# One-core transformer layer: attention queries and keys held as three 16-bit parts in DRAM rows, and probabilities weighted in two groups per unit

**Trace summary.** How to read it: one execution, slowest core, us unless ns; L and a number is a source line. 1 busy time by engine, 2 the same in 40 slices (tenths; PEclk the granted TensorE clock), 3 DMA queues, 4 the chain that set the end, 5 groups by cost and what they waited for, 6 DMA issues and landing times. The chain is left out here.

```text
span 699.1 us, 15667 instructions
## 1 busy us (share of the span) xinstructions
PE 584.3 (84%) x4085; PEld 411.1 (59%) x4086; DVE 499.2 (71%) x1492; ACT 444.8 (64%) x802; POOL 357.6 (51%) x580
## 2 busy tenths in 40 slices
PE   3778999999999999999865671369999999999930
PEld 2443555555555555555464561358888888888820
DVE  6977888788888888888117898948766666666627
ACT  2662888888888888887721684635555555555534
POOL 6120666666666666665517300046677777666420
PEclk9995999999999999999986555669999999999975
DMA  5100122222222222222287940011111111111149
GB/s 162 29 3 23 51 78 82 78 81 79 81 79 80 80 79 79 78 78 79 75 220 201 338 137 1 0 31 47 46 46 46 44 46 43 47 46 46 39 115 260
DMA packets 52885, 56.84 MB, mean 81 GB/s; under 512 B 8576, under 2 KB 34560, under 8 KB 52848
## 3 DMA queue, kind: packets, MB, share of 16 engines
q1 hardware_dynamic: 46144, 43.80, 22.1%
q0 software_dynamic: 4640, 9.38, 4.9%
q10 hardware_dynamic: 2064, 3.21, 1.8%
HBM read 24.97 MB, written 17.50 MB: 61 GB/s over the span
## 5 line engine op out<-in xcount | busy, mean ns | idle before, releaser
L451 DVE CUSTOM_DVE_ANT_0 b_unused<-b_max_ps,above 128x512 f32<-128x512 f32 (+2 forms) x384 | 186.0, 512 | 55.5 <-PE b_max_ps L478 50.3
L642 POOL TENSOR_SCALAR_AFFINE_SELECT b_probs<-b_probs 128x256 f32<-128x256 f32 (+1 forms) x320 | 109.3, 361 | 124.9 <-ACT b_probs L592 91.2
L592 ACT ACTIVATE b_probs<-b_ab_ps 128x1024 f32<-128x1024 f32 x128 | 131.1, 1027 | 25.0 <-PE b_ab_ps L506 22.9
L478 PE MATMUL b_max_ps<-k_bf,q_own 128*128 (+4 forms) x512 | 131.9, 314 | 6.4 <-DVE b_row_max L451 4.3
L1254 POOL DMA_INDIRECT d_h<-h_rows,src x71 | 69.0, 971 | 88.6 <-POOLq L675 66.2
L506 PE MATMUL b_ab_ps<-q_pack,b_k_own 128*128 128x512 f32 (+2 forms) x384 | 97.0, 361 | 0.6 <-ACT b_probs L592 0.6
L536 PE MATMUL b_o_ps<-b_probs,v_aug 128*32 128x512 f32 (+3 forms) x1024 | 95.5, 447 | 1.2 <-POOL b_probs L642 1.1
L1260 POOL DMA_INDIRECT y_rows<-d_y,dst x71 | 70.1, 988 | 46.8 <-DVE d_y L1428 43.2
L478 PEld LDWEIGHTS b_max_ps<-k_bf,q_own 128*128 128x128 bf16 x512 | 42.6, 98 | 83.9 <-DVE b_row_max L451 71.5
L1414 DVE TENSOR_TENSOR d_g<-d_silu,d_ps 128x512 f32<-128x512 f32 x71 | 48.8, 688 | 45.6 <-ACT d_silu L1363 28.7
L506 PEld LDWEIGHTS b_ab_ps<-q_pack,b_k_own 128*128 128x128 f32 x384 | 69.2, 194 | 13.4 <-issue 2.2
(11 more groups left out here) (213 smaller groups left out, 1111.3 us busy)
## 6 DMA issues: line engine op xcount, KB each, us to landing
sums<-out_T SPq DMA_DIRECT2D x32, 256.0 KB, 2.0
k_pack<-k_hi SPq DMA_DIRECT2D x64, 64.0 KB, 2.0
q_pack<-q_hi SPq DMA_DIRECT2D x64, 64.0 KB
w_lo<-in_w_T SPq DMA_DIRECT2D x4, 1024.0 KB, 9.3
a_x<-in_x SPq DMA_DIRECT2D x4, 512.0 KB, 8.6
q_own<-q_bf SPq DMA_DIRECT2D x128, 8.0 KB
k_pack<-k_lo SPq DMA_DIRECT2D x32, 64.0 KB, 1.9
q_pack<-q_lo SPq DMA_DIRECT2D x32, 64.0 KB
```

Of the source, the lines that this page charges most:

```text
L451: last = nc.vector.tensor_tensor_reduce(unused[:, at, c:c + n], max_ps[at][:, c:c + n], above[:, L - n:L], 1.0, -LOWEST, ALU.add, ALU.max, ...
L478: last = nc.tensor.matmul(bank[:, c:c + 128 * (i + 1)], q_own[:, gv, j, i * 128:(i + 1) * 128], k_bf[:, bass.ds(bv * L, 128 * (i + 1))], s ...
L592: nc.scalar.activation(probs[:, g % 2, j // 2, 1024 * (j % 2):1024 * (j % 2 + 1)], ab_ps[:, 1024 * (j % 2):1024 * (j % 2 + 1)], ACT.Exp, s ...
L642: nc.gpsimd.affine_select(out=p, in_=p, pattern=pattern, compare_op=ALU.is_ge, fill=0.0, base=0, channel_multiplier=-1).then_inc(masked, 1)
```

**Starting point.**

- time, median of 3: 698.86 us
- profiled execution, its own time: 700.99 us
- profiled execution, span: 699.1 us
- mean granted TensorE clock: 0.899 of full speed
- busy share PE / DVE / ACT / POOL: 84% / 71% / 64% / 51%
- projection stage ends, first fill of attention: about 49.5 us
- HBM read / written: 24.97 MB / 17.50 MB

**Task.**

```python
mod = (silu(c) @ wmod).reshape(8, 6, 1, -1)          # sa, ca, ga, sb, cb, gb
h = layernorm(x) * (1 + ca) + sa                     # x: 8 x 512 x 128
q, k, v = split(h @ W_qkv + b_qkv)                   # 16 heads of 8
scores = q @ k.T / sqrt(8), causal; attn = softmax(scores)
x = x + ga * ((attn @ v) @ W_out + b_out)
h = layernorm(x) * (1 + cb) + sb
x = x + gb * mixture(h)                              # 8 experts, two per token, silu(h w1) * (h w3) @ w2
```

**Modification.** Queries and keys are split into three bfloat16 parts (hi, mid, lo) in the projection stage. Every batch's parts are stored to DRAM as rows, six combinations of parts for keys and queries (48 rows per head), and loaded from there as packs that already hold each head's own rows; one more row of each pack holds the maxima or ones. The masks and mask products of `own_keys` go. The same packs serve the fills and the exact scores. The four transposes of the maxima become one, and the values are weighted as `w0 w1` and `w2 w3`.

```diff
+PIECES = 6
+KROWS = PIECES * DK
+QROWS = KROWS + 1
-def load_own_queries(sp, keep, b, g): ...    (4 transfers)
-def load_pack(sp, keep, b, g): ...           (6 transfers)
+def load_packs(sp, keep, b, g):
+    cols, landed = bass.ds(b * L, L), keep["packs_in"][g]
+    for odd in range(2):
+        start, heads = QROWS * odd, slice(HG * g + odd, HG * (g + 1), 2)
+        sp.dma_start(keep["k_own"][start:start + KROWS, g, odd:HG:2, :], keep["k_rows"][:, heads, cols]).then_inc(landed, 16)
+        sp.dma_start(keep["q_pack"][start:start + QROWS, g, :, :], keep["q_rows"][:, heads, cols]).then_inc(landed, 16)
+STORED_EARLY, STORES = 3, 6
+def store_pieces(sp, keep, b):
+    cols, done = slice(b * L, (b + 1) * L), keep["stored"][min(b, 2)]
+    pairs = ((slice(0, 1), slice(1, 3)), (slice(1, 2), slice(1, 3)), (slice(0, 3, 2), slice(0, 2)))
+    for n, both in enumerate(pairs):
+        for which, rows in enumerate((keep["k_rows"], keep["q_rows"][0:KROWS])):
+            slots = rows.rearrange("(s r) h t -> (r h) s t", r=DK)
+            sp.dma_start(slots[:, 2 * n:2 * n + 2, cols],
+                         keep["pieces"][:, which, both[which], cols].broadcast_to([128, 2, L])).then_inc(done, 16)
...
 # projection, ScalarE, per batch
-                nc.scalar.activation(k_bf[:, cols], k_hi[:, cols], ACT.Copy)
+                for which in range(2):
+                    act.wait_ge(rest_done, 2 * b + which + 1)
+                    nc.scalar.activation(mid[which][:, cols], rest[:, par, which, :], ACT.Copy).then_inc(mid_done, 1)
 # projection, VectorE, per batch, beside the two operations that were there
+            def low_parts(b):
+                for which in range(2):
+                    dve.wait_ge(mid_done, 2 * b + which + 1)
+                    nc.vector.tensor_tensor(lo[which][:, b * L:(b + 1) * L], rest[:, b % 2, which, :],
+                                            mid[which][:, b * L:(b + 1) * L], ALU.subtract).then_inc(lo_done, 1)
...
+            for b in range(STORED_EARLY):
+                sp.wait_ge(lo_done, 2 * b + 2)
+                store_pieces(sp, keep, b)
+                if b == 1:
+                    sp.wait_ge(rows_in, 48)
+                    sp.wait_ge(keep["stored"][0], 16 * STORES)
+                    for g in range(G):
+                        load_packs(sp, keep, 0, g)
...
 # attention
-SLOT_ORDER = "a0 f t f a1 f w0 f c0 c1 f w1 f a2 f w2 f a3 f w3 f c2 c3".split()
+SLOT_ORDER = "a0 f a1 f t w0 w1 f f c0 c1 f a2 f f w2 w3 f a3 f c2 c3 f".split()
...
+            store_pieces(sp, keep, STORED_EARLY)
             sp.wait_ge(neg_done, 1)
             load_max(0)
...
+                if ahead(u, 3) and not first(u, 1):
+                    sp.wait_ge(c_done, u * 2)
+                    load_packs(sp, keep, *where(b, g, 3))
...
+                if first(u, NB - 1 - STORED_EARLY):
+                    store_pieces(sp, keep, STORED_EARLY + 1 + u)
...
-                    last = nc.tensor.matmul(ab_ps[:, at:at + n], k_own[:, par, j, kt * 128:(kt + 1) * 128],
-                                            q_pack[:, par, L - n:L], start=True, stop=True)
+                    last = nc.tensor.matmul(ab_ps[:, at:at + n], k_own[:, g, j, kt * 128:(kt + 1) * 128],
+                                            q_pack[:, g, j // 2, L - n:L], start=True, stop=True)
...
-                for i in range(TB):
-                    last = nc.tensor.transpose(c_ps[0:HG, i * 128:(i + 1) * 128], row_max[:, par, i, :], ident[:])
+                nc.tensor.transpose(c_ps[0:HG * TB, 0:128], row_max[:, par, :, :, :].rearrange("p a b i -> p (a b i)"), ident[:])\
...
-                nc.scalar.activation(neg_max[:, par, :].bitcast(F32R), c_ps[0:HG, :], ACT.Copy, scale=-1.0).then_inc(neg_done, 1)
+                nc.scalar.activation(neg_max[:, par, :], c_ps[0:HG * TB, 0:128], ACT.Copy, scale=-1.0).then_inc(neg_done, 1)
-            def own_keys(b, g, u): ...           (ScalarE, two products per unit)
-            def own_keys(b, g): ...              (GpSimd, two products per unit)
+            k_own = [128, G, HG, L] BF16, q_pack = [128, G, 2, L] BF16   (k_own was [128, 2, HG, L] F32R)
```

More of the change, by code:

```diff
@@ L87, in qkv_phase @@
         csil = sb("csil", [128, NB])
-        q_hi, q_lo, k_hi, k_lo = (keep[n] for n in ("q_hi", "q_lo", "k_hi", "k_lo"))
-        q_bf, k_bf, v_all = keep["q_bf"], keep["k_bf"], keep["v_all"]
+        v_all = keep["v_all"]
+        hi, mid, lo = ([keep["pieces"][:, which, at, :] for which, at in places]
+                       for places in (((0, 0), (1, 1)), ((0, 1), (1, 2)), ((0, 2), (1, 0))))
+        rest, wqk, wqk_done = sb("rest", [128, 2, 2, L]), sb("wqk", [128, 2, D]), sem("wqk_done")
         x = sb("x", [128, NT, D])
@@ L99, in qkv_phase @@
         sign, mag = sb("sign", [128, NB]), sb("mag", [128, NB])
-        x_in = [sem(f"x_in{i}") for i in range(NB // 2)]
+        x_in = [sem(f"x_in{i}") for i in range(3)]
         w_in, c_in = sem("w_in"), sem("c_in")
@@ L108, in qkv_phase @@
         q_done, k_done, v_done = sem("q_done"), sem("k_done"), sem("v_done")
-        hi_done, lo_done = sem("hi_done"), sem("lo_done")
-        set_in, zeroed, packs_set, q_bf_done = sem("set_in"), sem("zeroed"), sem("packs_set"), sem("q_bf_done")
-        one_rows = sb("one_rows", [128, 1])
+        hi_done, rest_done, mid_done, lo_done = sem("hi_done"), sem("rest_done"), sem("mid_done"), sem("lo_done")
+        set_in, rows_set = sem("set_in"), sem("rows_set")
+        rows_in = sem("rows_in")
+        one_rows = sb("one_rows", [G * HG // 2, L], BF16)
         block = ctx.enter_context(nc.Block())
@@ L117, in _ @@
             v_aug = keep["v_aug"]
-            pool.dma_start(keep["head_mask"][:], io["head_mask"]).then_inc(set_in, 16)
-            pool.dma_start(one_rows[:], io["one_rows"]).then_inc(set_in, 16)
             pool.dma_start(keep["above"][:, L - 128:L], io["above"]).then_inc(set_in, 16)
-            nc.gpsimd.memset(keep["q_own"][:].bitcast(F32), 0.0)
-            nc.gpsimd.memset(keep["q_pack"][:].bitcast(F32), 0.0)
+            nc.gpsimd.memset(keep["q_pack"][:].rearrange("p g j n -> p (g j n)").bitcast(F32), 0.0).then_inc(rows_set, 1)
+            nc.gpsimd.memset(one_rows[:], 1.0).then_inc(rows_set, 1)
             for part, value in ((slice(0, DK), 0.0), (slice(DK, 2 * DK), 1.0), (slice(2 * DK, 32), 0.0)):
                 nc.gpsimd.memset(v_aug[:, :, :, :, part].rearrange("p a t j d -> p (a t j) d"), value)
[L125 to L130, removed]
             nc.gpsimd.memset(keep["above"][:, 0:L - 128], 0.0)
+            pool.wait_ge(w_in, 48)
+            nc.gpsimd.tensor_copy(wqk[:].rearrange("c w (r h) -> c w r h", r=DK),
+                                  wqkv[:, 0:2 * D].rearrange("c (w h r) -> c w r h", w=2, r=DK)).then_inc(wqk_done, 1)
+            pool.wait_ge(set_in, 16)
             nc.gpsimd.tensor_copy(keep["above_bf"][:], keep["above"][:, L - 128:L])
-            pool.wait_ge(w_in, 48)
             nc.gpsimd.tensor_copy(keep["ident_bf"][:], ident[:])
-            with pool.Fori(0, NB) as b:
-                pool.wait_ge(hi_done, b * 2 + 1)
-                nc.gpsimd.tensor_copy(q_bf[:, bass.ds(b * L, L)], q_hi[:, bass.ds(b * L, L)]).then_inc(q_bf_done, 1)
         @block.sync
@@ L142, in _ @@
                 tiles = slice(2 * TB * i, 2 * TB * (i + 1))
[L143 to L150, removed]
+                if i == 1:
+                    sp.wait_ge(c_in, 32)
+                sp.dma_start(x[:, tiles, :], io["x"][:, tiles, :]).then_inc(x_in[min(i, 2)], 16)
+            sp.wait_ge(rows_set, 3)
+            sp.dma_start(keep["q_rows"][KROWS, :, :], keep["q_pack"][0:H, :, :, :]).then_inc(rows_in, 16)
+            for odd in range(2):
+                row = QROWS * odd + KROWS
+                sp.dma_start(keep["k_own"][row:row + 1, :, odd:HG:2, :], one_rows[:]).then_inc(rows_in, 16)
+            for b in range(STORED_EARLY):
[6 more added lines that the diff above has]
+                        load_packs(sp, keep, 0, g)
         @block.scalar
@@ L156, in _ @@
             act.dma_start(wqkv[:], io["wqkv"]).then_inc(w_in, 16)
-            act.dma_start(bias_qk[:], io["bias_qk"]).then_inc(w_in, 16)
+            act.dma_start(bias_qk[:], io["bias_qk"].rearrange("(h r) w -> r h w", r=DK)).then_inc(w_in, 16)
             act.dma_start(ident[:], io["ident"]).then_inc(w_in, 16)
@@ L182, in _ @@
                 par, cols = b % 2, slice(b * L, (b + 1) * L)
[L183 to L188, removed]
+                for which, (done, acc) in enumerate(((k_done, k_ps), (q_done, q_ps))):
+                    act.wait_ge(done, b + 1)
+                    nc.scalar.activation(hi[which][:, cols], acc[par][:], ACT.Identity,
+                                         bias=bias_qk[:, 1 - which:2 - which]).then_inc(hi_done, 1)
                 if b in (1, 3):
@@ L210, in statistics @@
                 tiles = slice(2 * TB * i, 2 * TB * (i + 1))
-                dve.wait_ge(x_in[i], 16)
```

(110 more changed lines are left out.)

9 lines of the change are left out of this document (1 added, 8 removed).

**Predicted.** The prediction took attention to be bounded by the two-bank ping-pong of TensorE and VectorE, with VectorE's 7.05 us per unit as floor. It summed 27 - 9 (projection) - 4 (stores) = 14 us saved: 685 us, range 668 to 698 us.

**Outcome.** New time over old: 0.9905, so faster.

The changed kernel takes 692.29 us (median of 4, 691.86 to 692.79), the kernel before 699.0 us beside it: a ratio of 0.9905, 95% interval 0.9888 to 0.9922, or 6.7 us less. The forecast was 685 us, 14 us less. The profiled execution took 692.79 us; its span is 691.0 us at a mean granted clock of 0.899, as before. The two profiled executions lie 8.1 us apart in span and not 6.7: the one of the kernel before took 700.99 us, 2 us more than its median.

The account below looks back on a forecast made before the run.

Parts of the forecast that it names:

- 0.88 us less in some 31 units, 27 us: Attention loop: a unit was to fall from 8.78 us to 7.9 us, saving 27 us over some 31 units.
- TensorE waiting for VectorE 23.8 us of 100: Attention loop: neither VectorE nor ScalarE is full; two fill banks ping-pong, TensorE waiting for VectorE 23.8 us of 100.
- the floor: Attention loop: VectorE's busy time, 7.05 us per unit, left unchanged by the change, as the least a unit could take.
- smaller gaps around the weighting groups: Attention, TensorE: half of the gaps around weighting groups was to go; no separate size given.
- the longer piece: Attention: `w0 w1` in one piece outlasts VectorE's queued work, so a unit takes 7.9 us, not the 7.05 us floor.
- leave the loop: Attention, ScalarE: losing 1.32 us of products and about 0.3 us of negation, it falls to about 5.7 us per unit.
- The projection was to cost 9 us: Projection stage, VectorE-bound: two more subtractions per batch cost 10 us, idle time hides one or two, leaving 9 us.
- The stores were to cost 4 us: First attention units: five batches' stores, at least 5.5 us each, stand ahead of the maxima's small transfers; 4 us lost.
- The term of the work: Projection stage: two more VectorE subtractions per batch, near 0.7 us each, 16 x 0.65 = 10 us in all.
- grouped weighting starving VectorE: Attention: a unit still takes 8.4 us, 12 us gained, projection and stores cost 20 us: 707 us; chance of slower 0.09.

**Why the prediction was wrong: the direction held, the gain was half.**

The main cause of the measured 6.7 us is that two parts of the change pull against each other. The 16-bit parts alone, with TensorE's order of before and the weighting still in four groups, bring the time to 680.84 us, a ratio of 0.9733 and 19.5 us less than the kernel before beside it (700.38 us). The new order, with the weighting in two groups, then costs 11.4 us (692.29 us). That makes 8.1 us and not 6.7 because the kernel before took 699.0 us beside the changed one. The new order costs without the parts too: put alone into the kernel before, it raised the time from 700.38 to 706.97 us. At least 6.9 of the 11.4 us are the grouping's: with one fill moved in between the two weighting groups of each pair, and nothing else, the changed kernel took 685.39 us. What the rest of the new order costs was not tried apart.

*The step that failed: "0.88 us less in some 31 units, 27 us".* A unit of attention went from 8.80 to 8.62 us, and 28 units gave 4.9 us. Four things were wrong in it.

- *TensorE was taken for an engine that waits.* The forecast saw TensorE waiting for VectorE 23.8 us of 100, and took VectorE's work, 7.05 us per unit, as the floor. But those 23.8 us are waits of weight loads, which stand beside matmuls still under way: the rows of the matmuls themselves cover 8.72 of a unit's 8.80 us. TensorE's own work, which the forecast never added up, was the length of a unit. A run bears this out: with three of the four transposes left out of the kernel before (0.60 us of TensorE's work become 0.27) a unit fell by 0.29 us, in the first five units, in which the key packs came in time. By these rows the change took 0.84 us of work off TensorE in a unit (8.72 to 7.88), but its idle time grew from 0.08 to 0.74 us. With the parts and the order of before it works 7.87 and stands idle 0.35 us. So the new order took no work off these rows and added 0.39 us of idle time to a unit. The ends of matmuls are modelled in the profile, and the changed kernel with a fill moved in between shows 8.11 us of work for the same matmuls; what is work and what idle is therefore known to some 0.2 us only.
- *The grouping was booked as half a gain.* The forecast counted smaller gaps around the weighting groups as a saving of TensorE's and saw in the longer piece only a reason why VectorE would not reach its floor. Measured, the new order adds 0.40 us to a unit of the changed kernel (8.22 to 8.62) and 0.32 us to one of the kernel before (8.80 to 9.12). VectorE had read both fill banks when TensorE was still in its 1.71 us of weighting, and stood idle 1.29 us until it could read the next fill. With one fill moved in between each pair its longest wait fell from 1.3 to 0.7 us and the unit to 8.38 us.
- *ScalarE was not in the loop.* It was the busier of the two engines that the forecast compared (41.48 against 40.17 us of 50), and the forecast let it leave the loop with the products of keys and mask. With these products left out, on GpSimd too, ScalarE's busy time fell by 13.8 us of 100 and a unit stayed at 8.80 us; the whole kernel took 697.04 us, 2.4 us less, and where these lie is not shown. The Trainium skill, page "Perfetto Trace Analysis", section "Identifying the Most-Contended Engine", says to find the engine with the highest occupancy and to optimize it first. Here that rule would have named ScalarE among the engines whose busy time it trusts, and the run shows nothing for it inside the loop; its next section, which looks for what ends the gaps of an engine, is the one that fits this case.
- *Even the parts alone gave less than 0.88 us.* With the order of before they take a unit from 8.80 to 8.22 us, 0.57 us. One transpose in place of four was worth 0.29 us in the kernel before. What the other pieces are worth was not taken apart by a run; the rows show shorter score products in TensorE's order, three products of one head in 0.60 us where they took 0.71 to 0.81 us. The next two fences are the groups by shape from 150 to 250 us, before and after, of the weight loads of these products (count, busy us, mean ns, idle time before them):

```profile
L506 PEld LDWEIGHTS b_ab_ps<-q_pack,b_k_own 128*128 128x128 f32 x138 | 24.7, 191 | 3.9 <-ACT b_probs L592 0.5
```

```profile
L524 PEld LDWEIGHTS b_ab_ps<-q_pack,k_own 128*128 128x128 bf16 x138 | 12.4, 98 | 9.3 <-ACT b_probs L603 1.0
```

A load of 128 x 128 weights fell from 191 to 98 ns with the 16-bit type. The Trainium skill, page "TensorE: Matmul & The Clock Gate", section "Weight-path perf modes — Fast Weight Load (FWL) and DoubleRow", says that loads of 128 columns are about twice as fast unless the type is float32; these rows agree.

*The projection was to cost 9 us and cost about 3.* In the two traces the first fill begins 3.2 us later (49.56 to 52.79 us). Over all traces it begins between 48.7 and 51.6 us in four with the projection of before and between 52.8 and 53.2 us in three with the changed one, so the 3.2 us are known to some 2 us only. The term of the work was right: the 16 new subtractions are busy 10.2 us in all (685 ns each, forecast 650). But the first projection also starts some 4 us earlier, at 12.4 us where it was 16.5. This part of the change is not among the lines of the diff shown, and the sum left it out: the second and later loads of the input wait behind the modulation weights, so that ScalarE takes up the modulation at 5.87 us where it was 7.96, and VectorE normalizes the first batch ahead of it. No run tried this by itself. The whole stage, from its first projection to the first fill, is 7 us longer (33.1 to 40.4 us).

*The stores were to cost 4 us and cost nothing that a trace shows.* While they run, with transfers at 0.78 of their time and 258 GB/s, the units take 8.61 us (81.98 to 90.59 to 99.20 us for two successive `v_aug`), as later without them (8.62).

*The end of attention was left out.* The last two units and the end took 24.06 us in the trace before and 19.30 after, 4.8 us less, as much as in the 28 units before them. About half of this is not the change's: in that one trace TensorE's granted clock lay at 0.50 for some 3 us there. Two runs with the keys as before, one with the new order alone and one with a single transpose, took 21.54 and 21.74 us at a clock of 1.00, so the change's own gain there is 2.2 to 2.4 us. Which piece of it gains them is not shown; leaving out the products of keys and mask gave 21.26 us.

That the time fell at all is in part luck. A unit gained a fifth of what was forecast. With that, the time would have risen, had the projection and the stores cost the 13 us forecast for them and not about 3. The end of attention, which the sum left out, helped too.

The strongest way to the other side had been named rightly, grouped weighting starving VectorE, with a unit of 8.4 us. The unit came out at 8.62 us, longer than that, and the time was still lower than before because projection and stores cost about 3 us and not 20.

**What to carry to other kernels.**

Where two engines hand two buffers to and fro and one of them works in a fixed order, add up that engine's own work first (here TensorE's matmul rows covered 8.72 of 8.80 us), and do not read waits of its weight loads as waits of its matmuls. The longest piece between two hand-overs counts as well: compare it with the work that the other engine has queued (here 1.71 us of weighting, in which VectorE ran out of filled banks for 1.29 us) before merging pieces. That an engine is busy most of the time (ScalarE 83.62 us of 100) does not say that it is in the loop; look at what ends its idle time, and at whether its partners wait for it. Test the order and the cost of the pieces as separate changes: here one was worth -19.5 us and the other +11.4 us, and the changed kernel shows only their sum.

**What the runs showed of the hardware.**

Stores and loads at 0.80 of the transfer time and 265 GB/s (81.0 to 98.7 us) left the compute of attention at its pace, 8.61 us per unit against 8.62 us at 71 GB/s. This had been expected to cost some microseconds, with the small transfers of the maxima queued behind the stores.

In the trace before, after a gap of 1.17 us between TensorE's matmuls (331.92 to 333.10 us), the granted clock lay at 0.50 (1.2 GHz) from 333 to 336 us. Eight weighting matmuls then took 1.78 us where they took 1.06 us at the full 2.4 GHz:

```profile
324.12 1.06 PE L536 MATMUL b_o_ps<-b_probs,v_aug 128*32 128x512 f32 x8
...
334.89 1.78 PE L536 MATMUL b_o_ps<-b_probs,v_aug 128*32 128x512 f32 x8
```

In the six other traces the clock stayed at 1.00 in the last two units, so one profiled execution alone put some 2 us on the end of attention.
